# One line of steps for a transformer block, and exponentials taken before the row maximum is complete

## The chip, the cores and the metric

The kernel runs on one Trainium2 chip, on its 8 cores. Every core works on two of the 16 sequences by itself; no core talks to another. The metric is the device time in microseconds of the slowest core. Five engines appear in the text: TensorE (PE, matrix products; PEld is its weight load), VectorE (DVE), ScalarE (ACT), GpSimd (POOL) and SyncE (SP), whose queue here issues transfers. PSUM is the memory that the matrix products write, in 8 banks of 512 float32 columns; SBUF is the working memory.

## The reference

For each sequence x of 2048 tokens by 1024 channels, one block adds attention and a gated mix to the input:

```python
xn = _layernorm(x)                       # over the 1024 channels, no weights
K, Q, V = jnp.split(xn @ W_kqv.T, 3, axis=-1)      # 16 heads of 64
Q, K = _rope(Q, pos, THETA), _rope(K, pos, THETA)
scores = jnp.einsum('bhqd,bhkd->bhqk', Q, K) / 8   # causal mask
attn = softmax(scores) @ V @ W_o.T
xr = mu_r * xn + (1.0 - mu_r) * xn_prev            # xn_prev: one token earlier
xk = mu_k * xn + (1.0 - mu_k) * xn_prev
ffn = sigmoid(xr @ W_r.T) * (square(relu(xk @ W_k.T)) @ W_v.T)
y = x + attn + ffn
```

## The kernel before, in words

A core handles its two sequences in 8 blocks of 512 tokens (b is 0 to 7, and J = b % 4 is the block's place in its sequence). Channels lie on the 128 partitions and tokens along the free dimension. Each block passes through separate phases, and every engine's program is written by hand in the same order of phases; semaphores are the only coupling.

- `wo(b - 1)`: the output projection of the block before, 8 groups of 8 matmuls of 512 columns (line 429).
- `kqv(b)`: 16 such groups for K and Q (line 444), then V, 128 matmuls of 256 columns (line 456). VectorE turns each K and Q group with the cosine and sine maps (lines 611 to 617), and between them makes the difference of neighbouring tokens and the two mixes (lines 629 and 620). The other half of the rotation, which crosses partitions, is added by accumulating transfers that GpSimd issues (line 310, `pt<-pt`), and SyncE's queue then copies the results to their places (line 246, `ktil<-pt`; line 253, `qdup<-pt`). TensorE's next work needs these copies.
- `stage(b)`: 64 attention units, each one head by 128 query tokens, against 512J + 128 to 512J + 512 keys. One unit takes scores (TensorE, lines 467 to 472), the negated row maximum (VectorE, line 653), exponentials with their sum (ScalarE, line 735), a transposing transfer of the result to the layout that the product with V wants (SyncE's queue, line 266, `pt<-pbuf`), and the product with V (line 513) some steps later. In J = 3, where a unit has up to 2048 keys, the scores come in two parts. VectorE takes the maximum of the first (line 658), then in one pass negates the second and finds the minimum over both (line 663), and only then ScalarE exponentiates the first part (line 739) and the second (line 741), both with the final maximum. Three slots of the probability buffer `pbuf` turn in J = 3, four in J = 2, six in J = 0 and 1.
- In the same 64 steps TensorE does the 24 groups of the gated mix (line 490; W_r, W_k, W_v), in quarters of two matmuls, and near the end of a stage the two sums of the next block's layer normalization (lines 405 and 412). VectorE centres and scales a whole block in two instructions (lines 582 and 592). GpSimd squares x (line 326), squares the activated keys (line 339), finishes the sigmoid (line 336) and spreads the reciprocals (line 347).

Weights are rounded to bfloat16 once: GpSimd issues 28 transfers that cast 512 KB each into a scratch tensor `wtmp` (line 302), and SyncE's queue loads them into five buffers as they are needed, 28 loads a block (line 231). A step here is one turn of the loop over `st`; a group is the matmuls of one 128-row strip of an output.

## Time and profile before

| | |
|---|---|
| median of 3 runs | 2158.35 us (2155.96 to 2160.94) |
| profiled execution, span of the slowest core | 2173.8 us |
| spans of the 8 cores in it | 2144.8 to 2173.8 us |
| PE, DVE, ACT, POOL busy | 1444.9, 1175.5, 812.6, 371.1 us |
| transfers | 364.76 MB, mean 168 GB/s |

The page gives no device time of its own for the profiled execution; its span is 0.7% above the median of the runs. Busy time is the time in which an engine works on an instruction; matmuls are pipelined, so a busy PE need not be at its peak. The granted clock (PEclk) is the share of 2.4 GHz that TensorE was allowed: 1.0 is 2.4 GHz, and a stretch between 0.5 and 1.0 is a mixture of 1.2 and 2.4 GHz. The DMA share is the busy time of the 16 transfer engines over the stretch; it can come out above 1.

### The profile page before, as it was taken

The page shows a single profiled execution, that of the slowest core. Times are in us where ns is not written, and L with a number is a line of the kernel's source. Part 1 is how long each engine was busy: PE and PEld are TensorE (multiplying, and loading weights), DVE is VectorE, ACT ScalarE, POOL GpSimd, SP SyncE. Part 2 cuts the span into 40 slices and gives each one's busy share as a digit, 9 for nine tenths or more (in the row PEclk, how much of TensorE's full clock was granted, in tenths as well). Part 3 has the DMA queues.
Part 4 walks back from the last instruction along what each step waited for, and adds up shares of the span by engine and source line. Part 5 has one row for each costly group of instructions (what it writes and reads, how often), then busy time and mean ns, then how long its engine had stood idle before and what let it go on. Part 6 is the DMA issues. An engine that isn't in the chain of part 4 may idle for free.

```text
span 2173.8 us, 28713 instructions; the slowest of 8 cores (2144.8 to 2173.8 us)
## 1 busy us (share of the span) xinstructions
PE 1444.9 (66%) x8576; PEld 653.5 (30%) x8576; DVE 1175.5 (54%) x1632; ACT 812.6 (37%) x1568; POOL 371.1 (17%) x485
## 2 busy tenths in 40 slices
PE   4527685767577685677648777577857768566655
PEld 1312233223333233222224223322333323322222
DVE  4403463575466663666556245456746676456653
ACT  0014303641266403665421331265126640356542
POOL 4303311220111210010202130122111121001000
PEclk8768787998899786777769887899879989778777
DMA  9999968998999968888859656999789996789774
GB/s 133 194 168 167 156 179 176 181 175 159 203 181 191 172 175 178 169 151 158 145 99 247 129 118 179 197 182 181 182 193 177 192 172 175 170 149 175 139 140 105
DMA packets 716277, 364.76 MB, mean 168 GB/s; under 512 B 616784, under 2 KB 678240, under 8 KB 715104
## 3 DMA queue, kind: packets, MB, share of 16 engines
q1 hardware_dynamic: 669056, 297.89, 66.6%
q0 software_dynamic: 47072, 65.03, 19.2%
q8 instruction: 75, 1.23, 0.3%
q14 instruction: 74, 0.61, 0.1%
HBM read 184.56 MB, written 31.46 MB: 99 GB/s over the span
## 4 chain that ended last, share of the span: by engine, by line
DMA 28%; PE 27%; SPq 19%; issue 10%; DVE 8%; ACT 6%; POOL 1%; another core or an unknown queue 1%; DVEq 0%; ACTq 0%; POOLq 0%
DMA pt<-pbuf 13%; SPq L266 12%; PE ps L490 7%; DMA qdup<-pt 6%; PE ps L444 5%; PE ps L429 5%; PE ps L513 5%; DMA pt<-pt 4%; SPq L274 4%; PE ps L467 3%; DVE nm L653 2%; DMA wtmp<-wkqvt 2%; ACT pbuf L735 2%; DMA wtmp<-wrt 2%; DVE pt L614 2%
## 5 line engine op out<-in xcount | busy, mean ns | idle before, releaser
L653 DVE TENSOR_REDUCE nm<-ps 128x1 f32<-128x128 f32 (+11 forms) x384 | 389.0, 1020 | 474.9 <-PE ps L472 387.1
L467 PE MATMUL ps<-ktil,qdup 64*128 64x512 bf16 (+3 forms) x1280 | 286.7, 398 | 427.3 <-DMA qdup<-pt 181.8
L735 ACT ACTIVATE pbuf<-ps,nm 128x128 bf16<-128x128 f32 (+11 forms) x384 | 364.9, 953 | 458.7 <-DVE nm L653 333.0
L490 PE MATMUL ps<-f,wbuf 128*128 128x512 bf16 x1536 | 472.9, 425 | 47.7 <-POOL f L339 23.3
L513 PE MATMUL ps<-pt,vtok 128*64 128x256 bf16 (+2 forms) x2048 | 202.5, 340 | 186.2 <-DMA pt<-pbuf 161.0
L467 PEld LDWEIGHTS ps<-ktil,qdup 64*128 64x128 bf16 x1280 | 72.7, 96 | 719.5 <-issue 718.8
L444 PE MATMUL ps<-xn,wbuf 128*128 128x512 bf16 x1024 | 232.1, 388 | 24.7 <-DMA wbuf<-wtmp 12.5
L739 ACT ACTIVATE pbuf<-ps,nm 128x1024 bf16<-128x1024 f32 x128 | 142.5, 1113 | 244.0 <-DVE ps L663 243.4
L775 ACT ACTIVATE vtok<-ps 128x256 bf16<-128x256 f32 x128 | 49.1, 383 | 472.4 <-PE ps L456 472.4
L663 DVE TENSOR_SCALAR_CACHE_REDUCE ps<-ps,nm 128x640 f32<-128x640 f32 (+3 forms) x128 | 139.9, 1093 | 140.1 <-PE ps L467 80.0
L513 PEld LDWEIGHTS ps<-pt,vtok 128*64 128x64 bf16 x2048 | 126.0, 130 | 228.7 <-issue 216.1
L658 DVE TENSOR_REDUCE nm<-ps 128x1 f32<-128x1024 f32 x128 | 156.2, 1220 | 58.0 <-PE ps L467 57.4
L490 PEld LDWEIGHTS ps<-f,wbuf 128*128 128x128 bf16 x1536 | 117.0, 101 | 213.5 <-issue 125.3
L347 POOL CAST rb<-rec 128x256 bf16<-128x256 f32 (+1 forms) x96 | 51.6, 537 | 609.5 <-DVE rec L678 609.2
L444 PEld LDWEIGHTS ps<-xn,wbuf 128*128 128x128 bf16 x1024 | 101.2, 99 | 154.3 <-issue 36.0
L310 POOL DMA_DIRECT2D pt<-pt x128 | 100.9, 1199 | 184.3 <-DVE pt L612 104.1
L456 PE MATMUL ps<-wbuf,xn 128*128 128x256 bf16 x1024 | 116.4, 277 | 10.4 <-DMA wbuf<-wtmp 10.4
L429 PE MATMUL ps<-attn,wbuf 128*128 128x512 bf16 x512 | 120.9, 399 | 2.6 <-DVE attn L687 2.6
L741 ACT ACTIVATE pbuf<-ps,nm 128x640 bf16<-128x640 f32 (+3 forms) x128 | 121.0, 945 | 0.0
L471 PE MATMUL ps<-mtile,sel 64*128 64x128 bf16 x512 | 120.6, 236 | 0.0
L336 POOL TENSOR_SCALAR f<-tmp 128x512 bf16<-128x512 f32 x64 | 39.4, 616 | 455.3 <-ACT tmp L749 451.3
L456 PEld LDWEIGHTS ps<-wbuf,xn 128*128 128x128 bf16 x1024 | 101.7, 99 | 25.7 <-issue 11.2
(60 smaller groups left out, 1310.9 us busy)
## 6 DMA issues: line engine op xcount, KB each, us to landing
wbuf<-wtmp SPq DMA_DIRECT2D x224, 512.0 KB, 5.4
pt<-pt POOLq DMA_DIRECT2D x128, 128.0 KB, 7.3
qdup<-pt SPq DMA_DIRECT2D x32, 512.0 KB, 12.7
y<-f POOLq DMA_DIRECT2D x8, 2048.0 KB, 7.9
xn<-x POOLq DMA_DIRECT2D x8, 1024.0 KB, 13.2
ktil<-pt SPq DMA_DIRECT2D x16, 512.0 KB, 11.2
pt<-pbuf SPq DMA_TRANSPOSE x512, 4.1
f<-x POOLq DMA_DIRECT2D x16, 512.0 KB, 11.4
```

What stands on the lines that cost most here:

```text
L266: e.dma_start_transpose(out=pt_set(b, s)[:, j, 0:kext // 128, 128 * tl:128 * tl + 128], in_=p_slot(b, st)[:, 0:kext]).then_inc(d_p[(64 * b ...
L429: mm = e.matmul(bank(fco % 4), wb3[i % NSLOT][:, dc, 128 * fc2:128 * fc2 + 128], attn3[:, dc, :], start=(dc == 0), stop=(dc == CH - 1))
L444: mm = e.matmul(bank(n % 4), wb3[i % NSLOT][:, ci, 128 * fc2:128 * fc2 + 128], xn3[:, ci, 1:513], start=(ci == 0), stop=(ci == CH - 1))
L456: mm = e.matmul(bank(m % 4)[:, 0:256], xn3[:, ci, 1 + 128 * tt:129 + 128 * tt], wb3[i % NSLOT][:, ci, :], start=(ci == 0), stop=(ci == CH ...
L467: mm = e.matmul(ps[:, co:co + N], qs, kt4[r:r + 64, h, chn // 2, 0:N], start=True, stop=not D)
L490: mm = e.matmul(bank(f_bank(b, n)), wb3[i % NSLOT][:, ci, 128 * fc2:128 * fc2 + 128], rhs[:, ci, :], start=(ci == 0), stop=(ci == CH - 1))
L513: mm = e.matmul(ps[64 * j:64 * j + 64, 512 * 6 + qs:512 * 6 + qh], vt3[:, kti, 64 * (h0 + j):64 * (h0 + j) + 64], pt_set(b, s)[:, j, kti, ...
L653: e.tensor_reduce(out=nm[:, u:u + 1], in_=ps[:, co:co + kext], axis=AX.X, op=OP.max, negate=True).then_inc(v_max, 1)
L658: e.tensor_reduce(out=nm0[:, u:u + 1], in_=ps[:, c0:c0 + 1024], axis=AX.X, op=OP.max, negate=True).then_inc(v_max, 1)
L663: e.tensor_scalar(out=ps[:, c1:c1 + k1], in0=ps[:, c1:c1 + k1], scalar1=-1.0, scalar2=nm0[:, u:u + 1], op0=OP.mult, op1=OP.min, accum_out= ...
L735: e.activation(P[:, 0:kext], ps[:, co:co + kext], AF.Exp, bias=nm[:, u:u + 1], scale=1.0, accum_out=l0[:, u:u + 1]).then_inc(a_exp, 1)
L739: e.activation(P[:, 0:1024], ps[:, c0:c0 + 1024], AF.Exp, bias=nm[:, u:u + 1], scale=1.0, accum_out=l0[:, u:u + 1]).then_inc(a_exp, 1)
```

## The change

The phases are gone. All dense groups (K, Q, V, the output projection O, the three of the mix R, F, G, and the two sums S, T of the layer normalization) stand in one list, and each gets a step number on one line of 512 steps, 64 for each block. A block's K, Q and V are made at the end of the stage before and the beginning of its own, its O in the stage after. A stage so holds 58 groups (62 in the first, 38 in the last) where it held 24 and the two sums. Only the first six K, Q, V groups stand ahead of the line, and the last 8 of O behind it. In J = 2 and 3 all of these go through one PSUM bank, in J = 0 and 1 through three.

Around this list other parts are changed:

- Rotation: VectorE writes the cosine product straight to its place and the sine product to a buffer; SyncE's queue issues four transfers that exchange partitions (`swap`), GpSimd adds (`rope`, two instructions of 1024 columns per pair of heads groups), and, except in J = 0, two transfers copy Q to the other half of the partitions (`dup`).
- Layer normalization and differences: `centre`, `scale` and `dif` are 24 GpSimd instructions of 512 columns a block (VectorE shares them in the first block only). The sigmoid's addition is folded into VectorE's multiply by the gate.
- Probability slots: six of 1024 columns, so three units in J = 2 and 3. Units come in sets of four everywhere, 16 sets a stage.
- J = 3: ScalarE exponentiates the first part as soon as the first part's own maximum is known, and the second part with the running one. A third, one-column exponential `ek` gives the factor between the two, GpSimd multiplies the first 1024 columns by it (`rescale`), and the transposing transfer waits for that (`g_pk`). The reciprocal's sum gets the same factor.
- Weights: laid out by load on the host, so that a cast reads one contiguous piece; 32 casts instead of 28, since K of odd blocks has its heads in turned order. Four buffers instead of five.

```diff
-NSLOT = 5
-NP = (6, 6, 4, 3)
-NPT = (4, 2, 3, 2)
-LAG = (9, 5, 4, 3)
-DUR = (2, 4, 2, 2)
-SQSTEP = (70, 66, 62, 61)
+NW = 32
+NSLOT = 4
+NPB = 6
+NPT = 5
+NATT = 9
+LAG = (5, 5, 4, 4)
+DUR = 2
+WK = (1, 1, 2, 2)
...
+def heads_groups(b, c):
+    return [("K", b, 2 * c), ("K", b, 2 * c + 1), ("Q", b, 2 * c), ("Q", b, 2 * c + 1),
+            ("V", b, 2 * c), ("V", b, 2 * c + 1)]
+def stage_groups(b):
+    out = []
+    if b == 0:
+        for c in (1, 2, 3):
+            out += heads_groups(0, c)
+        out += eight("R", 0) + eight("F", 0, 0, 4) + [("S", 1, 0)] + eight("F", 0, 4, 8) + [("T", 1, 0)] + eight("G", 0)
+    else:
+        out += heads_groups(b, 3) + eight("O", b - 1) + eight("R", b, 0, 4)
+        if b + 1 < NBLK:
+            out += [("S", b + 1, 0)]
+        out += eight("R", b, 4, 8) + eight("F", b)
+        if b + 1 < NBLK:
+            out += [("T", b + 1, 0)]
+        out += eight("G", b)
+    if b + 1 < NBLK:
+        for c in (0, 1, 2):
+            out += heads_groups(b + 1, c)
+    return out
+def group_step(k, n):
+    return k if k < 14 else 14 + 50 * (k - 14) // (n - 14)
+PRO = [("S", 0, 0), ("T", 0, 0)] + heads_groups(0, 0)
...
+def evac_step(n):
+    return STEP[n] + DELAY[STEP[n] // 64 % NJ]
+def dense_bank(n):
+    if STEP[n] >= 0 and STEP[n] < END and (STEP[n] // 64) % NJ >= 2:
+        return 7
+    return (7, 4, 5)[n % 3]
...
+    def p_slot(b, u):
+        s = p_pos(b, u) % NPB
+        return pbuf[:][:, 1024 * s:1024 * s + 1024 * WK[b % NJ]]
...
+        def swap(b, c):
+            k = 4 * b + c
+            e.wait_ge(v_d, V_D[NUM[("Q", b, 2 * c + 1)]])
+            if k > 0:
+                e.wait_ge(g_rope, 2 * k)
+            for o in (0, 32, 64, 96):
+                e.dma_start(out=kw3[o:o + 32, :, :], in_=ks3[o ^ 32:(o ^ 32) + 32, :, :]).then_inc(d_sw, 16)
+        def dup(b, c):
+            e.wait_ge(g_rope, 2 * (4 * b + c) + 2)
+            for r in (0, 64):
+                e.dma_start(out=qd4[64 - r:128 - r, 2 * c:2 * c + 2, 1, :], in_=qd4[r:r + 64, 2 * c:2 * c + 2, 0, :]
+                            ).then_inc(d_dup, 16)
...
+        def turn(b, u):
+            h, t, tl, j = unit(u)
+            J, s, r = b % NJ, u // 4, u % 4
+            kext = 512 * J + 128 * (t + 1)
+            U = 64 * b + u
+            if J < 3:
+                e.wait_ge(a_exp, parts_before(b) + u + 1)
+            else:
+                e.wait_ge(a_exp, parts_before(b) + 2 * u + 2)
+                e.wait_ge(g_pk, 64 * (b // NJ) + u + 1)
+            if r % 2 == 0 and (r == 0 or WK[J] == 2):
+                pos = t_pos(b, s) + (r // 2 if WK[J] == 2 else 0)
+                if pos >= NPT:
+                    e.wait_ge(p_pv, 2 * t_set(pos - NPT) + 2)
+            e.dma_start_transpose(out=pt_head(b, s, j)[:, 0:kext // 128, 128 * tl:128 * tl + 128],
+                                  in_=p_slot(b, u)[:, 0:kext]).then_inc(d_p[U % NPB], 16)
...
+        def rope(b, c):
+            k = 4 * b + c
+            e.wait_ge(d_sw, 64 * (k + 1))
+            for q in range(2):
+                dst = (qd4[:, 2 * c:2 * c + 2, 0, :] if q else kt4[:, 2 * c:2 * c + 2, b % NJ, :])
+                e.tensor_tensor(out=dst, in0=dst, in1=kw3[:, 2 * q:2 * q + 2, :], op=OP.add).then_inc(g_rope, 1)
+        def rescale(b, u):
+            e.wait_ge(a_ek, 64 * (b // NJ) + u + 1)
+            P = p_slot(b, u)
+            e.tensor_scalar(out=P[:, 0:1024], in0=P[:, 0:1024], scalar1=ek[:, u:u + 1], scalar2=None, op0=OP.mult
+                            ).then_inc(g_pk, 1)
...
-        for b in range(NBLK):
-            for g in range(1, 12):
-                load(NGRP * b + g)
-            k_moves(b)
-            for g in range(12, 16):
-                load(NGRP * b + g)
-            q_moves(b)
-            load(NGRP * b + 16)
-            stage(b)
-        e.wait_ge(d_y, 16 * NBLK)
...
+        for g in range(END):
+            b, st = g // 64, g % 64
+            if 0 < g <= 64 * NBLK and (g - 1) // 64 % NJ == 3:
+                rescale((g - 1) // 64, (g - 1) % 64)
+            for S in REC_AT[g]:
+                spread(S)
+            for bb in (b, b + 1):
+        for g in range(END):
+            b, st = g // 64, g % 64
+            if g < 64 * NBLK:
+                scores(b, st, 0)
+            for S, part in PV_AT[g]:
+                pv(S, part)
+            if g < 64 * NBLK and b % NJ == 3:
+                scores(b, st, 1)
+            for n in AT[g]:
+                dense(n, 0)
+            for n in AT[g]:
+                dense(n, 1)
+        for n in range(len(DENSE) - len(EPI), len(DENSE)):
+            dense(n, 0)
...
+        for g in range(END):
+            b, st = g // 64, g % 64
+            if g < 64 * NBLK:
+                row_max(b, st)
+            for S in EV_AT[g]:
+                evac(S)
+            for n in EVAC_AT[g]:
+                if DENSE[n][0] not in ON_ACT:
+                    dense(n)
+            for S in REC_AT[g]:
+                recip(S)
+            if g < 16:
+                mix(0, g // 2, g % 2)
+            if b + 1 < NBLK:
...
+            if J < 3:
+                co = 512 * ((u % 4), 2 * (u % 2), 3 * (u % 2))[J]
+                e.activation(P[:, 0:kext], ps[:, co:co + kext], AF.Exp, bias=nm[:, u:u + 1], scale=1.0,
+                             accum_out=l0[:, u:u + 1]).then_inc(a_exp, 1)
+            else:
+                c0, c1, k1 = 1024 * (2 * u % 3), 1024 * ((2 * u + 1) % 3), kext - 1024
+                e.activation(P[:, 0:1024], ps[:, c0:c0 + 1024], AF.Exp, bias=nm0[:, u:u + 1], scale=1.0,
+                             accum_out=l0[:, u:u + 1]).then_inc(a_exp, 1)
+                e.wait_ge(v_max, parts_before(b) + 2 * u + 2)
+                e.activation(P[:, 1024:kext], ps[:, c1:c1 + k1], AF.Exp, bias=nm[:, u:u + 1], scale=-1.0,
+                             accum_out=l1[:, u:u + 1]).then_inc(a_exp, 1)
+                if b >= NJ:
+                    e.wait_ge(g_pk, 64 * (b // NJ - 1) + u + 1)
...
+        for g in range(END):
+            b, st = g // 64, g % 64
+            if g < 64 * NBLK:
+                soft(b, st)
+            for n in EVAC_AT[g]:
+                if DENSE[n][0] in ON_ACT:
+                    dense(n)
+                if DENSE[n][0] == "T":
+                    ln_rstd(DENSE[n][1])
...
```

TensorE between the stages of block 3 and block 4, before: the last product with V, then the whole of `wo` and `kqv`, then the first scores.

```order
L513 MATMUL ps<-pt,vtok 64x256 x30
L513 MATMUL ps<-pt,vtok 64x128 x2
L429 MATMUL ps<-attn,wbuf 128x512 x64
L444 MATMUL ps<-xn,wbuf 128x512 x128
L456 MATMUL ps<-wbuf,xn 128x256 x128
L467 MATMUL ps<-ktil,qdup 128x128
L471 MATMUL ps<-mtile,sel 128x128
L472 MATMUL ps<-mtile,sel 128x64
```

The same place after (lines are those of the changed kernel: 677 to 682 scores, 700 product with V, 624 and 615 dense groups).

```order
L615 MATMUL ps<-wbuf,xn 128x256 x16
L677 MATMUL ps<-ktil,qdup 128x512 x2
L700 MATMUL ps<-pt,vtok 64x256 x14
L677 MATMUL ps<-ktil,qdup 128x512 x2
L681 MATMUL ps<-mtile,sel 128x128
L682 MATMUL ps<-mtile,sel 128x64
L677 MATMUL ps<-ktil,qdup 128x128
L681 MATMUL ps<-mtile,sel 128x128
L682 MATMUL ps<-mtile,sel 128x64
L700 MATMUL ps<-pt,vtok 64x256 x12
L700 MATMUL ps<-pt,vtok 64x128 x2
L624 MATMUL ps<-xn,wbuf 128x512 x8
```

The 320 dense matmuls in a row are gone; the first scores of block 4 follow the last of block 3 with nothing between them, and one dense group stands in each step.

GpSimd at the beginning of the stage of block 3, before (355 adds x, 364 stores y, 310 the rotation's transfers, 318 loads x, 336 the sigmoid, 347 the reciprocals).

```order
L355 DMA f<-x 128x2048 x2
L347 CAST rb<-rec 128x256 x3
L364 DMA y<-f 128x4096
L310 DMA pt<-pt 32x2048 x16
L318 DMA xn<-x 128x8x512
L336 TENSOR_SCALAR f<-tmp 128x512 x4
L347 CAST rb<-rec 128x512
L336 TENSOR_SCALAR f<-tmp 128x512 x3
```

GpSimd within the stage of block 3, after (487 is `rescale`, 452 squares x, 494 spreads reciprocals, 331 is `centre`).

```order
L487 TENSOR_SCALAR pbuf<-pbuf,ek 128x1024
L452 TENSOR_TENSOR swp<-xn 128x512 x2
L487 TENSOR_SCALAR pbuf<-pbuf,ek 128x1024 x2
L494 CAST rb<-rec 128x256
L487 TENSOR_SCALAR pbuf<-pbuf,ek 128x1024 x3
L331 TENSOR_TENSOR xn<-xn,mean 128x512 x2
L487 TENSOR_SCALAR pbuf<-pbuf,ek 128x1024
L494 CAST rb<-rec 128x256
```

Every step of a J = 3 stage now has one instruction of 1024 columns on GpSimd, and up to two of 512 columns of other work queue ahead of the next one.

## Rows read from the trace of the kernel before

**Rows 1.** The page: span, and busy time of three engines

```profile
span 2173.8 us, 28713 instructions; the slowest of 8 cores (2144.8 to 2173.8 us)
PE 1444.9 (66%) x8576; PEld 653.5 (30%) x8576; DVE 1175.5 (54%) x1632; ACT 812.6 (37%) x1568; POOL 371.1 (17%) x485
```

**Rows 2.** Chain of waits between blocks 4 and 5: start us, us, what

```profile
1542.84 12.46 PE ps L429 x57
1555.30 15.71 PE ps L444 x72
...
1587.51 12.64 DMA pt<-pt
...
1602.22 14.98 DMA qdup<-pt
```

**Rows 3.** Busy by stretch: PE, PEld, DVE, ACT, POOL; then PEclk, DMA share, GB/s

```profile
1207.00:1326.00 119.00, 88.05 (x463) 33.73 (x461) 49.82 (x92) 48.90 (x148) 27.74 (x34) 0.83 0.58 120
...
1405.00:1542.00 137.00, 101.54 (x599) 37.51 (x594) 86.17 (x93) 77.56 (x148) 28.21 (x34) 0.89 0.92 166
1542.00:1588.00 46.00, 45.44 (x233) 22.53 (x232) 36.09 (x63) 1.85 (x5) 12.04 (x17) 1.00 0.80 216
...
1619.00:1805.00 186.00, 125.33 (x870) 57.68 (x870) 119.79 (x109) 105.57 (x148) 29.18 (x42) 0.85 0.90 167
...
1883.00:2149.00 266.00, 165.64 (x1047) 68.28 (x1048) 157.00 (x243) 146.12 (x271) 21.37 (x34) 0.74 0.78 145
```

**Rows 4.** Groups by shape: busy us, mean ns of one, idle before

```profile
L658 DVE TENSOR_REDUCE nm<-ps 128x1 f32<-128x1024 f32 x128 | 156.2, 1220 | 58.0 <-PE ps L467 57.4
L739 ACT ACTIVATE pbuf<-ps,nm 128x1024 bf16<-128x1024 f32 x128 | 142.5, 1113 | 244.0 <-DVE ps L663 243.4
...
L620 DVE SCALAR_TENSOR_TENSOR f<-f,mu2s,xn 128x512 bf16<-128x512 bf16 x128 | 90.6, 746 | 0.0
...
L339 POOL TENSOR_TENSOR f<-f 128x512 bf16<-128x512 bf16 x64 | 66.5, 1040 | 247.9 <-ACT f L751 247.9
...
L614 DVE SCALAR_TENSOR_TENSOR pt<-ps,mapblk 128x512 bf16<-128x512 f32 x64 | 43.9, 686 | 16.8 <-DMA mu2s<-mu 13.1 <-PE ps L444 2.8
...
L336 POOL TENSOR_SCALAR f<-tmp 128x512 bf16<-128x512 f32 x64 | 39.4, 616 | 455.3 <-ACT tmp L749 451.3 <-DVE rec L678 3.9
...
L582 DVE TENSOR_TENSOR xn<-xn,f 128x4096 bf16<-128x4096 bf16 x8 | 36.4, 4548 | 5.0 <-POOL f L326 5.0
```

**Rows 5.** The page: the second pass of VectorE and ScalarE in J = 3

```profile
L663 DVE TENSOR_SCALAR_CACHE_REDUCE ps<-ps,nm 128x640 f32<-128x640 f32 (+3 forms) x128 | 139.9, 1093 | 140.1 <-PE ps L467 80.0
...
L741 ACT ACTIVATE pbuf<-ps,nm 128x640 bf16<-128x640 f32 (+3 forms) x128 | 121.0, 945 | 0.0
```

**Rows 6.** SyncE's queue, line 266, block 4 and block 7: ns min/median/max

```profile
L266 SPq DMA_TRANSPOSE pt<-pbuf x64: 1092/1176/4117, 1208.2 to 1322.4; - x64
...
L266 SPq DMA_TRANSPOSE pt<-pbuf x64: 1319/1628/9103, 1883.8 to 2140.9; - x64
DMA to landing us min/median/max: 3.8/4.4/12.2
```

**Rows 7.** Line 302, casts issued in the first 20 us

```profile
L302 POOL DMA_DIRECT2D wtmp<-wkqvt x8: 912/1342/1778, 2.6 to 7.8; - x8
DMA to landing us min/median/max: 17.5/37.9/60.5
```

**Rows 8.** The page: transfer queues, packets, MB, share of 16 engines

```profile
q1 hardware_dynamic: 669056, 297.89, 66.6%
q0 software_dynamic: 47072, 65.03, 19.2%
```

**Rows 9.** The page: issues by line, KB each, median us to landing

```profile
pt<-pt POOLq DMA_DIRECT2D x128, 128.0 KB, 7.3
qdup<-pt SPq DMA_DIRECT2D x32, 512.0 KB, 12.7
...
ktil<-pt SPq DMA_DIRECT2D x16, 512.0 KB, 11.2
```

1015 lines of the change are left out of this document (507 added, 508 removed).

## The prediction

> **What bounds the kernel now.** I read busy shares first, then the chain of waits, then busy time by stretch, then instruction durations, SyncE's queue and the transfers. No engine is full: PE is busy 66% of the span, DVE 54%, ACT 37%, POOL 17% [rows 1]. The chain shows one large hole per block. Between blocks 4 and 5 the output projection begins at 1542.84 us; K and Q, then V, follow; the last rotation transfer takes 12.64 us and the copies of Q 14.98 us, and only at 1617.2 us can scores begin [rows 2]. That is 74.4 us without attention, 7 times in the kernel: 521 us. Inside the attention stages the loads are also far from full [rows 3]: PE is busy 88 of 119 us in J = 0, 102 of 137 in J = 1, 125 of 186 in J = 2, 166 of 266 in J = 3. There each unit goes round a loop of scores, maximum, exponential, free bank. In J = 3 ScalarE idles 243.4 us in front of its first exponential for VectorE's second pass [rows 4].
>
> **What PE must do.** 72 dense matmuls of 512 columns took 15.71 us at a granted clock of 1.00, so 218 ns each, 0.426 ns a column [rows 2, 3]. The 58 groups of a full stage are 58 x 8 x 0.218 = 101 us (38 in the last: 66 us). Attention adds, from the loops, 53,248 + 65,536 J columns (scores 20,480 + 32,768 J, as much again for the product with V, masks 12,288): 23, 51, 79, 106 us for J = 0 to 3. So PE needs 124, 152, 180, 208 us a stage at 2.4 GHz, and 173 us in the last. The dense stretch ran at 1.00, the mixed stages at 0.83 to 0.89 and J = 3 at 0.74 [rows 3]; the new stages have PE busy most of the time, so I take 0.95: 131, 160, 190, 219 and 182 us.
>
> **What the others must do.** VectorE: the stage's busy time now [rows 3] plus what moves into it: 32 rotation halves at 0.69 us (22), 8 additions of O (5.5), 16 mixes at 0.746 (12) [rows 4] gives 90, 126, 160 and 197 us, less up to 9 us of centring and scaling that leave where they were inside. SyncE's queue: 64 transposes at 1.18 us in J = 0 and 1.63 in J = 3 [rows 6], in between for the others, 16 small ones at about the shortest of these, some 52 other issues (28 loads, 16 exchanges, 8 copies) at an estimated half of one: about 128, 137, 151, 160 us. ScalarE: 146 us in J = 3 [rows 3], with the factors and V some 175. GpSimd: 24 instructions for the normalization and differences, 8 squares at 1.04 us [rows 4], 8 rotation additions of 1024 columns at twice that (17), and 8 us of small ones: near 60 us plus transfers' issues; in J = 3 also 64 rescales. The trace has no rescale. The nearest rows are 0.616 us for one input and 512 columns, and 1.04 us for two inputs [rows 4]. Its bounds are 0.6 us and 2.1 us; I take 1.2, twice the one-input row, since it has one input: 77 us. So GpSimd is below 150 us of some 250.
>
> Here a rule speaks against the change. A whole-block centring on VectorE is 4.55 us, 0.57 us per 512 columns, while GpSimd's two-input instruction is 1.04 [rows 4]. The Trainium skill (GPSIMD Engine Reference, Engine selection) says to keep elementwise work of two inputs on VectorE, as GpSimd is about twice as slow; the rows agree, at 1.8 times. By that rule alone 16 such instructions a block cost GpSimd 17 us where VectorE paid 9. The Trainium skill (SBUF — State Buffer, Who interferes with whom) adds that a VectorE tensor_tensor with both inputs in SBUF and a reading GpSimd instruction lock each other out for an instruction; here that would touch 16 mixes a block, at most 12 us of GpSimd's time. No row shows such a wait. Neither changes the sum, because GpSimd has the room.
>
> **J = 3, the early exponential.** The first exponential now waits for 1.22 us of VectorE instead of 1.22 + 1.09 [rows 4, 5], and banks come free that much sooner. What is late next is the slot: of three slots of `pbuf`, one is held through first exponential 1.11, second 0.95, the sum reads and the factor 0.6 (an estimate, two thirds of the 0.95 us pass), rescale 1.2, SyncE's turn, and 4.4 us to landing [rows 4 to 6], with a microsecond of queueing on GpSimd and one on SyncE: 10.3 us, 3.4 us a step. Behind a waiting rescale stand GpSimd's normalization, rotation additions (4 us in a row) and reciprocals; behind a waiting transpose all of SyncE's loads; and TensorE's product with V four steps later waits for both. VectorE needs 3.0, PE 3.4 us a step. Three nearly equal loops do not overlap perfectly; I take 4.0 us, 255 us a stage, against 4.16 now.
>
> **The sum.** For the others I take PE's need and a tenth on top: J = 0: 148 us (now 119, with 34 groups of 1.745 us less, 59 us; so half of that is absorbed), J = 1: 175, J = 2: 210, last stage 243. The tenth is a choice. None would be the dense stretch; today's stages stand 1.35 to 1.6 times above their PE time, but they have less to fill their waits with. The beginning goes by casts: the first 8 land within 60.5 us of the first issue at 2.6 us, 7.2 us each [rows 7]. Attention begins after about six, near 65 us. The first stage cannot end before the cast of the last weight that it uses, the 27th, 194 us; with the loads beside them I take 215 us for beginning and stage 0. The end is a last product with V, 8 groups (14 us), and the store: 35 us, against the 25 us that follow the last product now.
>
> 215 + 175 + 210 + 255 + 148 + 175 + 210 + 243 + 35 = 1666 us of span, against 2173.8 us [rows 1], 508 less. As the span of the profiled execution lies 0.7% above the median of the runs, I forecast 1666 x 0.993 = 1655 us.
>
> Bounds: with PE never waiting at 0.95 and the beginning at its 200, the sum is 200 + 160 + 190 + 219 + 131 + 160 + 190 + 182 + 25 = 1457. With no part of the added 59 us absorbed in J = 0 to 2 and J = 3 at 266 + 59, it is 215 + 196 + 245 + 325 + 178 + 196 + 245 + 290 + 35 = 1925. The range stays within these two.
>
> **Rivals.**
> 1. Transfers become the bound. Their engines are busy 66.6 + 19.2% of the span, 1448 + 417 us [rows 8]. The rotation now moves 16.8 MB of accumulations and 25.2 of copies [rows 9]; after it is 16.8 and 6.3 in the hardware queue. So 1438 + about 321 = 1759 us of the same work remain. J = 1 runs at a share of 0.92 and the copies' stretches higher; against it stands that in J = 3 the median landing, 4.4 us, is near the shortest, 3.8 [rows 6], so the share counts waiting too. At a share of 0.97 this gives 1813 us.
> 2. The clock stays at 0.85 in the mixed stages, as in J = 0 to 2 today [rows 3]. The stages other than J = 3 and the last then grow by 0.95/0.85, 12% of 918 us: 1655 + 108 = 1763 us. For it speaks that every mixed stage has such a clock, against it that it is lowest where PE idles most.
> 3. Nearly all is absorbed: half-way from the forecast to the lower bound, about 1550 us. The dense groups give every wait something to do; against it stands that TensorE works strictly in order, and that one bank carries all dense groups in J = 2 and 3.
> 4. Slower than before: three slots in J = 2 and 3. If a transpose queues behind loads and exchanges and lands in L us, a step costs (5.9 + L)/3 in J = 3 and (2.2 + L)/3 in J = 2, 128 steps each, beside 748 us for all else. At L = 13 that is 806 + 649 + 748 = 2203, or 2188 us; it decides from L = 12.7. The longest landing in block 7 is 12.2, but the median is 4.4 [rows 6].
> 5. The early exponential does nothing, because the factor and GpSimd's rescale give its time back: J = 3 at today's 4.16 plus 1.2 for the rescale, 343 us instead of 255 and 243: 1666 + 188 = 1854, or 1841 us.
>
> **Chances.** Forecast 0.52 (its own range 1590 to 1740), rival 1 0.15, rival 2 0.09, rival 3 0.13, rival 4 0.03, rival 5 0.08. The range 1560 to 1850 leaves out half of rival 3, rival 4 and the upper tail of rivals 1 and 5, some 0.17. A difference under 0.2% is what a measurement of this kernel cannot tell from none. Faster 0.96, same 0.01, slower 0.03.
>
> **What would show it.** Right: no stretch of more than 10 us without scores after the first; PE busy near 85% at a clock over 0.9; 64 J = 3 steps in 240 to 270 us, with the first exponential waiting for the first part's maximum only; rescale near 1.2 us; attention's start near 65 us. Wrong: a DMA share near 1 with landings twice today's (rival 1); PEclk of 0.85 in J = 1 (rival 2); ScalarE waiting for `pt<-pbuf` in J = 2 and 3 (rivals 4, 5); GpSimd's queue over 80% busy. The forecast falls if the stage in J = 1 is not near 175 us, as two of those carry its plainest step.

## The result and the profile after

The changed kernel takes 1921.16 us (median of 3 runs, 1919.21 to 1926.56) against 2158.35: a ratio of 0.891 (0.8887 to 0.8933), faster by 237 us. The forecast was 1655 us, 503 us less, in a range of 1560 to 1850. The sign came out as forecast, the time did not: it lies above the range, and of the expected gain less than half is there. Some executions ran a few per cent longer, with the cores of one half of the chip or of both at a lower granted clock: the ratios and their intervals leave these out, the medians of runs do not.

The page of the changed kernel, busy times and the shares in 40 slices; they answer to [rows 1]:

```profile
span 1919.2 us, 31421 instructions; the slowest of 8 cores (1900.9 to 1919.2 us)
PE 1390.7 (72%) x8832; PEld 651.1 (34%) x8832; DVE 1117.2 (58%) x1641; ACT 824.4 (43%) x1632; POOL 971.7 (51%) x775
POOL 7114453462233424799966454345233422778862
PEclk7688789898989899899787899989999998887877
DMA  9799997999999998988987968899999899998995
q1 hardware_dynamic: 657792, 295.81, 76.3%
q0 software_dynamic: 18976, 50.35, 17.2%
```

GpSimd went from 371.1 to 971.7 us busy, and in two places of the span it is nearly full: those are the J = 3 stages. The same cut by stages (from the first row maximum of one stage to that of the next; the first row is the beginning, the last the end after the last row maximum) answers to [rows 3]. Columns: stretch, length, busy time and count of PE, PEld, DVE, ACT and POOL, granted clock, DMA share, GB/s.

```profile
0.00:92.00 92.00, 21.66 (x84) 9.45 (x85) 20.56 (x30) 3.73 (x5) 40.25 (x53) 0.69 0.88 131
92.00:318.00 226.00, 158.00 (x869) 72.28 (x867) 94.88 (x184) 54.88 (x157) 87.50 (x92) 0.83 0.95 165
318.00:498.00 180.00, 152.71 (x993) 72.07 (x993) 113.52 (x164) 83.19 (x160) 75.19 (x77) 0.94 1.04 205
498.00:734.00 236.00, 180.22 (x1199) 86.02 (x1197) 148.15 (x163) 108.44 (x154) 74.89 (x77) 0.93 1.00 196
734.00:1041.00 307.00, 212.76 (x1381) 98.12 (x1377) 213.10 (x321) 166.95 (x347) 252.92 (x140) 0.86 0.88 174
1041.00:1209.00 168.00, 142.60 (x854) 66.76 (x851) 83.25 (x167) 54.39 (x156) 78.22 (x78) 0.94 0.79 169
1209.00:1390.00 181.00, 155.04 (x999) 72.55 (x999) 114.26 (x165) 82.74 (x159) 75.37 (x77) 0.93 1.07 211
1390.00:1619.00 229.00, 177.05 (x1197) 84.88 (x1195) 147.89 (x164) 108.47 (x154) 75.40 (x77) 0.95 1.00 200
1619.00:1877.00 258.00, 172.01 (x1156) 78.68 (x1156) 172.07 (x274) 157.61 (x332) 201.65 (x97) 0.83 0.91 175
1877.00:1919.00 42.00, 18.68 (x114) 10.27 (x114) 9.47 (x18) 4.01 (x10) 10.32 (x9) 0.76 0.47 109
```

Against the forecast's terms, in us:

| term | forecast | measured | miss |
|---|---|---|---|
| beginning and first stage | 215 | 318 | +103 |
| J = 1, two stages | 350 | 361 | +11 |
| J = 2, two stages | 420 | 465 | +45 |
| J = 3, first | 255 | 307 | +52 |
| J = 0, second | 148 | 168 | +20 |
| J = 3, last | 243 | 258 | +15 |
| end | 35 | 42 | +7 |
| span | 1666 | 1919 | +253 |

So the phases' holes are gone, as said, and J = 1 is close in its time. Two places carry most of the miss: the beginning with its stage, and J = 3 with GpSimd 82% busy. The rescale, by the page (line, engine, operation, count, busy, mean ns, idle before), and what SyncE's queue and ScalarE waited for between 734 and 1041 us (total, times, longest):

```profile
L487 POOL TENSOR_SCALAR pbuf<-pbuf,ek 128x1024 bf16<-128x1024 bf16 x128 | 369.0, 2902 | 47.6 <-ACT ek L886 45.8
L468 POOL TENSOR_TENSOR ktil<-ktil,swp 128x1024 bf16<-128x1024 bf16 x32 | 67.8, 2119 | 288.6 <-DMA swp<-swp 288.6
SPq L383 <- POOL pbuf L487: 87.7, 41, 7.9
ACT pbuf L878 <- DMA pt<-pbuf: 84.3, 32, 9.2
```

One rescale takes 2.90 us, more than the two-input instruction of equal size (2.12 us). The transposes wait for it 41 times in this stage, and ScalarE's first exponential then waits for a slot: the loop of `pbuf` slots, longer by GpSimd.

The chain of waits of the beginning (start, length, what); "wbuf<-wtmp" is a weight load, "swp<-swp" the exchange of the rotation:

```profile
4.83 15.07 DMA wtmp<-wall
...
19.98 33.32 DMA wbuf<-wtmp
...
53.53 6.30 PE ps L624 x16
59.83 14.85 another core or an unknown queue
...
82.25 0.62 SPq L366
...
84.17 2.54 DMA swp<-swp
...
91.18 0.26 PE ps L677
```

The first load, issued at 19.98 us, lands after 33 us, and the second, issued at 24.3 us, after 50: the 14.85 us of the chain are TensorE's wait for it. The median load of the whole kernel takes 4.7. Eight casts of 512 KB had been issued when the first load was. But so had eight in the kernel before, where the first two loads landed after 10 us. The times to landing of the first two loads, in the kernel before and in the changed one:

```profile
DMA to landing us min/median/max: 10.4/10.5/10.6
DMA to landing us min/median/max: 33.3/41.8/50.3
```

First scores come at 91 us instead of the forecast 65.

### The profile page after: what moved, and what is told of

Its sections match the earlier page's. It is cut to its first block, busy times and chain, and to the rows that moved or that the text cites. A ratio compares the mean times of both kernels' runs of the same rounds, so it can differ in the third digit from the quotient of the medians.

```text
span 1919.2 us, 31421 instructions; the slowest of 8 cores (1900.9 to 1919.2 us)
## 1 busy us (share of the span) xinstructions
PE 1390.7 (72%) x8832; PEld 651.1 (34%) x8832; DVE 1117.2 (58%) x1641; ACT 824.4 (43%) x1632; POOL 971.7 (51%) x775
## 2 busy tenths in 40 slices
DMA packets 676935, 348.16 MB, mean 181 GB/s; under 512 B 618896, under 2 KB 633248, under 8 KB 676256
## 4 chain that ended last, share of the span: by engine, by line
PE 24%; SPq 23%; DMA 18%; issue 11%; DVE 10%; POOL 9%; ACT 3%; another core or an unknown queue 1%; DVEq 0%; ACTq 0%; POOLq 0%
PE ps L624 17%; SPq L388 14%; DMA rr<-rb 6%; DMA pt<-pbuf 6%; POOL pbuf L487 6%; DMA swp<-swp 4%; DVE nm L789 4%; SPq L366 3%; PE ps L677 3%; SPq L395 2%; PE ps L700 2%; SPq L348 2%; DMA wbuf<-wtmp 2%; DVE ktil L755 1%; ACT pbuf L874 1%
## 5 line engine op out<-in xcount | busy, mean ns | idle before, releaser
L487 POOL TENSOR_SCALAR pbuf<-pbuf,ek 128x1024 bf16<-128x1024 bf16 x128 | 369.0, 2902 | 47.6 <-ACT ek L886 45.8
L677 PE MATMUL ps<-ktil,qdup 64*128 64x512 bf16 (+3 forms) x1280 | 260.5, 370 | 165.4 <-ACT pbuf L878 109.4
L624 PE MATMUL ps<-xn,wbuf 128*128 128x512 bf16 x1024 | 279.6, 421 | 110.4 <-DMA wbuf<-wtmp 48.7
L624 PE MATMUL ps<-xr,wbuf 128*128 128x512 bf16 x1024 | 278.4, 421 | 43.7 <-POOL xr L472 14.5
L700 PE MATMUL ps<-pt,vtok 128*64 128x256 bf16 (+1 forms) x2304 | 180.7, 286 | 123.8 <-DMA pt<-pbuf 92.6
L494 POOL CAST rb<-rec 128x256 bf16<-128x256 f32 x128 | 61.7, 482 | 411.5 <-DVE rec L817 411.1
L468 POOL TENSOR_TENSOR ktil<-ktil,swp 128x1024 bf16<-128x1024 bf16 x32 | 67.8, 2119 | 288.6 <-DMA swp<-swp 288.6
L826 DVE TENSOR_TENSOR attn<-ps,rr 128x256 bf16<-128x256 f32 x128 | 53.6, 418 | 179.6 <-DMA rr<-rb 174.2
L624 PEld LDWEIGHTS ps<-xr,wbuf 128*128 128x128 bf16 x1024 | 97.5, 105 | 174.4 <-issue 92.3
L615 PE MATMUL ps<-wbuf,xn 128*128 128x256 bf16 x1024 | 130.1, 283 | 23.6 <-ACT vtok L903 11.9
L624 PE MATMUL ps<-attn,wbuf 128*128 128x512 bf16 x512 | 133.8, 410 | 16.9 <-DVE rt L767 11.2
L624 PE MATMUL ps<-xk,wbuf 128*128 128x512 bf16 x512 | 131.6, 403 | 14.4 <-ACT xr L898 11.8
```

The source lines that it names most:

```text
L487: e.tensor_scalar(out=P[:, 0:1024], in0=P[:, 0:1024], scalar1=ek[:, u:u + 1], scalar2=None, op0=OP.mult).then_inc(g_pk, 1)
L615: mm = e.matmul(out[:, 256 * half:256 * half + 256], xn3[:, ci, 1 + 128 * tt:129 + 128 * tt], w3[:, ci, :], start=(ci == 0), stop=(ci == C ...
L624: mm = e.matmul(out, w3[:, m, 128 * (x % 2):128 * (x % 2) + 128], rhs, start=f, stop=l)
L677: mm = e.matmul(ps[:, co:co + N], qd4[r:r + 64, h // 2, chn % 2, 128 * t:128 * t + 128], kt4[r:r + 64, h // 2, chn, 0:N], start=True, stop ...
L700: mm = e.matmul(ps[64 * j:64 * j + 64, 512 * 6 + qs:512 * 6 + 256], vt3[:, kti, 64 * (h0 + j):64 * (h0 + j) + 64], pt_head(b, s, j)[:, kti ...
```

## The experiments

Stage times below are medians over the 8 cores, in us. For the changed kernel they are: first scores at 91, then 226, 179, 232, 306 for blocks 0 to 3, 165, 181, 230, 257 for blocks 4 to 7, end 43. Ratios are to the kernel before, run on the same chip. Of each edit only the lines that matter are shown, with `...` or a remark in brackets for what is left out. My theory was that GpSimd's rescale makes J = 3 long, and that the casts' transfers make the first stage long; the rivals were that the three slots alone or all transfers together do it.

### J = 3: the factor and who applies it

**No early exponential.** The first exponential waits for the final maximum and uses it; no factor, no rescale.

```
-            e.wait_ge(v_max, ... (u + 1 if J < 3 else 2 * u + 1))
+            e.wait_ge(v_max, ... (u + 1 if J < 3 else 2 * u + 2))
-                e.activation(P[:, 0:1024], ..., bias=nm0[:, u:u + 1], ...
+                e.activation(P[:, 0:1024], ..., bias=nm[:, u:u + 1], ...
-            rescale(...)   (and the factor, its waits and g_pk)
```

> The changed kernel with J = 3 put back to the final maximum: both exponentials wait for the second pass, no factor, no rescale. Theory A (the rescale, 2.84 us each on GpSimd, sets the J = 3 stages): the stages drop from 307 and 258 us to about 265 and 225, total 1921 - 75 = 1846 us. Rival B (the early exponential is worth its price; without it the wait of some 1 us per unit comes back): stages stay within 10 us, total 1910 to 1990. Rival C (transfers or TensorE set J = 3): no change beyond 10 us.

Measured: 1903.85 us, ratio 0.8711 (0.8639 to 0.8783), which is 43 us less than the changed kernel by the ratios; J = 3 281 and 246 us, block 4 156. The stages are shorter than rival B had them and longer than theory A's 265 and 225. The early exponential as built is worse than none: 25 and 11 us of J = 3, and 9 behind it.

**Early exponential, no rescale.** The rescale and every wait for it are left out, so the first part of each J = 3 row keeps the first part's maximum.

> The changed kernel with the early exponential and the factor, but without the rescale itself (the first 1024 columns keep the scale of their own maximum, so part of the softmax is left out), and the transpose does not wait for it. Theory A: the J = 3 stages drop to 235 to 250 us, total about 1800. Rival C: no more than 20 us in total. The difference to the run with the final maximum is what the early exponential is worth by itself: A expects 20 to 50 us.

Measured: 1845.08 us, ratio 0.851 (0.8465 to 0.8554); J = 3 268 and 220, above the 235 to 250 expected in the first, and block 4 159. So the rescale costs 38 and 37 us, and the early exponential by itself is worth 13 and 26 against the final maximum.

**The rescale on VectorE**, one step later in its order, in place of GpSimd.

```
         def rescale(b, u):      (now in VectorE's program, called from row_max for u - 1)
             e.wait_ge(a_ek, 64 * (b // NJ) + u + 1)
             e.tensor_scalar(out=P[:, 0:1024], in0=P[:, 0:1024], scalar1=ek[:, u:u + 1], ...)
```

> The rescale moved to VectorE, between its two passes of the next unit. If VectorE takes 0.3 to 0.6 us for 1024 bfloat16 columns, theory A expects 1815 to 1850 us; if it takes 1.1 us, VectorE comes to some 285 us a stage and the time stays near 1900. Rival C: no change.

Measured: 1868.01 us, ratio 0.8632 (0.8597 to 0.8667); J = 3 283 and 231. The trace of this kernel, the same instruction on the other engine, and its first J = 3 stage:

```profile
L783 DVE TENSOR_SCALAR pbuf<-pbuf,ek 128x1024 bf16<-128x1024 bf16 x128 | 75.8, 593 | 24.9 <-ACT ek L894 24.8
739.00:1020.00 281.00, 198.74 (x1381) 94.66 (x1378) 233.13 (x386) 169.63 (x348) 77.31 (x77) 0.92 0.96 190
```

The instruction takes a fifth of its time on GpSimd; VectorE is now 83% busy there, and 23 and 26 us come back. The whole is 18 us above the 1815 to 1850 us expected for such a duration: 15 and 11 us of the cost stay.

**Half a rescale on GpSimd** (512 of 1024 columns; the rest stays unscaled), and **the rescale as a two-input product** with the factor broadcast:

```
-            e.tensor_scalar(out=P[:, 0:1024], in0=P[:, 0:1024], scalar1=ek[:, u:u + 1], ...)
+            e.tensor_scalar(out=P[:, 0:512], in0=P[:, 0:512], scalar1=ek[:, u:u + 1], ...)
and
+            e.tensor_tensor(out=P[:, 0:1024], in0=P[:, 0:1024],
+                            in1=ek[:, u:u + 1].broadcast_to([128, 1024]), op=OP.mult)
```

> GpSimd rescales only the first 512 of the 1024 columns (the other 512 keep the scale of their own maximum, so part of the softmax is left out). If its time goes by columns, the instruction falls from 2.84 to near 1.45 us, close to the 1.2 us that the prediction took. Theory A: the J = 3 stages come to within 10 us of those without any rescale (267 and 218 us), total 1850 to 1870: a rescale of the predicted size would have been nearly free. Rival (any wait for GpSimd costs, whatever its length): about half-way or worse, 1885 and up.

> The rescale as a two-input product with the factor repeated along the columns, still on GpSimd. By the rotation's additions, 2.12 us for 1024 columns, it should take 2.1 instead of 2.84 us. Theory A: between the changed kernel and the half rescale, J = 3 stages about 285 and 238 us, total 1880 to 1895. Rival: no change, since GpSimd is still in the chain.

Their rows, of the half and of the two-input form:

```profile
L487 POOL TENSOR_SCALAR pbuf<-pbuf,ek 128x512 bf16<-128x512 bf16 x128 | 202.8, 1585 | 137.2 <-ACT ek L886 136.7
```

```profile
L487 POOL TENSOR_TENSOR pbuf<-pbuf,ek 128x1024 bf16<-128x1024 bf16 x128 | 245.3, 1918 | 111.4 <-ACT ek L886 107.5
```

Measured: 1891.39 us, ratio 0.8741 (0.8695 to 0.8788), J = 3 286 and 238; and 1899.59 us, ratio 0.8793 (0.8765 to 0.882), J = 3 295 and 243. With no rescale at 268 and 220 and the full one at 306 and 257 this is a dose row: 0, 1.59, 1.92, 2.90 us a rescale give 268, 286, 295, 306. The half rescale was expected to be nearly free and costs 18 us in each stage, about half of the full one, as its rival said; the two-input form came 10 and 5 us above its expected 285 and 238. The same work in another form of instruction takes a third less time.

### The beginning and the first stage

**12 casts instead of 32.** All loads read one of the first 12 cast weights; 20 casts are left out (the values are those of other weights).

```
+WMAP = {w: CASTS[i % 12] for i, w in enumerate(CASTS)}
-            for k in range(12, NW):      (cast(k) in steps 0 to 38)
```

> Only the first 12 weight pieces are cast and the later loads read those (wrong weights, same loads); 20 of the 32 casts are left out. Theory D (the casts, by their traffic, stretch stage 0): stage 0 drops from 226 us to about that of block 4, 168 to 185, total 1921 - 45 = 1875 us. Rival E (stage 0 is slow by cold start and waits of its own order): under 10 us. The 92 us before the first scores stay in either case.

Measured: 1863.0 us, ratio 0.8636 (0.8562 to 0.871). First scores at 91 as in the changed kernel, the stage behind them 169 instead of 226, all others unchanged, as theory D said. The stage in this kernel:

```profile
92.00:260.00 168.00, 149.34 (x856) 70.81 (x867) 97.72 (x184) 54.75 (x156) 79.30 (x74) 0.94 0.73 159
```

So 20 casts cost 57 us of the first stage, and without them the clock there is 0.94 instead of 0.83. They do it by crowding, not by landing too late: SyncE's queue waits for no cast in the first stage of the changed kernel. There TensorE's longest waits are for small transfers and what follows them (the first three lines, 92 to 318 us); the median transpose lands after 6.7 us, and after 3.6 with 12 casts (the last two lines). The 23.6 us are one wait, for VectorE's product with the reciprocals, whose transfer (`rr<-rb`) took 29.3 us to land. With 12 casts TensorE is idle for 19 us of the stage instead of 68.

```profile
PE ps L700 <- DMA pt<-pbuf: 25.6, 3, 13.2
PE ps L700 <- DVE attn L826: 23.6, 1, 23.6
PE ps L624 <- DVE ktil L755: 16.5, 3, 11.3
...
pt<-pbuf SPq DMA_TRANSPOSE x62, 6.7
...
pt<-pbuf SPq DMA_TRANSPOSE x62, 3.6
```

**Casts in two pieces** each (256 KB), **later casts** (casts 4 to 12 wait until three loads have landed, behind GpSimd's share of the first centring), and **casts ordered by need, in halves, with the rescale on VectorE** (casts 7 to 12, k = 6 to 11, stand behind the first rotation addition):

```
+            for i in range(2):
+                e.dma_start(out=wtmp_h[w][:, 1024 * i:...], in_=w_h[w][:, 1024 * i:...]).then_inc(d_cast[w], 16)
and
+        for i in range(3):
+            e.wait_ge(d_w[i], 16)
         for k in range(3, 6):
             cast(k)
and
-        for k in range(3, 8):
+        for k in range(3, 6):
             ...
         rope(0, 0)
+        for k in range(6, 12):
+            cast(k)
```

> The changed kernel with each of the 32 casts issued as two transfers of 1024 columns a row instead of one contiguous piece. Theory F (the contiguous cast makes a few very large pieces, behind which loads, exchanges and transposes of stage 0 wait in the transfer engines): stage 0 drops by 20 to 40 us from 226, total near 1890. Rival G (it is the amount that counts, not the piece): within 8 us. Slower by more would say that the pieces cost by their number.

> Casts 3 to 11 are issued only when the loads of the first three weight pieces have landed. Theory F2 (the first load, 33 us from issue to landing, waits behind the five casts issued 2.5 us before it): the first scores come at 55 to 65 us instead of 92, but stage 0 then waits for later casts, so the total gains 0 to 20 us. Rival: the first load waits for its own cast; nothing moves.

> As the one before, with casts 6 to 11 issued behind the first rotation addition, so that the first loads and exchanges have only six casts beside them. Theory D (stage 0 goes by the transfers' total, not by their order): first scores at 55 to 65 us, stage 1 begins at the same time as before within 8 us, total 1850 to 1865. Rival: the whole 10 us earlier start is kept, total 1845.

Measured: halves 1913.61 us, ratio 0.8829 (0.8785 to 0.8873), first scores at 71, first stage 232. Late casts 1927.02 us, 0.8897 (0.8852 to 0.8941), 94 and 222: there the first three loads landed within 5 to 11 us, but the exchange of 4 x 128 KB, issued from 51.1 us on, then took 34 us each to land, with six casts not yet landed, and the first scores were not early. Casts in order 1860.94 us, 0.8609 (0.858 to 0.8638), 62 and 244. Theory F missed, as the stage with halves is not shorter but 6 us longer. What the halves gave is the start: the first two loads land after 13.3 and 12.4 us, with the same casts issued around them, so it was mostly the contiguous form of the casts that held the loads up. Beginning and first stage together are 317 us in the changed kernel and 303, 316 and 306 in these three. Of the 20 us of earlier start the halves keep 14, and of the 29 us the casts in order keep 11, which is what theory D of that run expected. The first stage of the kernel with halves:

```profile
71.00:303.00 232.00, 163.27 (x884) 73.99 (x883) 95.61 (x184) 56.99 (x160) 96.57 (x109) 0.83 1.01 169
```

### All transfers, SyncE's queue, and J = 2

**A quarter of each weight load** (512 of 2048 columns of the buffer, after the first four; the rest of a buffer keeps older weights), and **loads issued by ScalarE** instead of SyncE's queue:

```
+            q = 2048 if i < NSLOT else 512
+            e.dma_start(out=wbuf[sl][:, 0:q], in_=wtmp_h[w][:, 0:q]).then_inc(d_w[sl], 16)
and
-                if STEP[LAST_OF[i - NSLOT]] == g:
+                if STEP[LAST_OF[i - NSLOT]] == g and g < 64:      (SyncE's program)
+                if STEP[LAST_OF[i - NSLOT]] == g and g >= 64:     (ScalarE's program, behind its work of the step)
```

> Every weight load after the first four brings only a quarter of its columns, so 220 of 224 loads move 128 KB instead of 512 KB (the rest of the buffer is stale, so the products are wrong). Theory H (transfers are a second bound in the stages with a DMA share near 1, J = 1 and J = 2): J = 1 drops from 180 to 160 us, J = 2 from 233 to 205, total 1921 - 120 = 1800. Rival I (TensorE and the chain of waits set these stages, the share only counts waiting packets): under 5 us a stage, total above 1885.

> From block 1 on, the weight loads are issued by ScalarE's queue instead of SyncE's (28 a block, some 0.5 us each, with their wait for TensorE). Theory J (SyncE's queue, about 125 of 168 us in the J = 0 stage, paces J = 0 and J = 1): these stages drop by 8 to 12 us each, total 1880 to 1900. Rival K (it does not): within 5 us, or slower, because ScalarE's exponentials queue behind the wait.

Measured: quarter loads 1873.12 us, ratio 0.8647 (0.8582 to 0.8712), every full stage 2 to 11 us shorter with 261.65 MB moved instead of 348.16. Neither theory had that size: J = 1 falls by 7 and 4 us, J = 2 by 8 and 9. Loads on ScalarE 1989.72 us, ratio 0.9186 (0.9144 to 0.9228), 4 to 13 us slower in every stage from J = 1 of the first sequence on, as rival K said. Whether exponentials stand behind a load's wait for its buffer, or behind the 0.33 us that issuing each of the loads takes there, is not separated. So 87 MB less gives 48 us over the whole span; no stage stands on the bytes of the loads alone. The number of packets is the same in both kernels, 676935, so this run says nothing of a bound by packets, most of which are not of the loads.

**J = 2**, three kernels. TensorE's waits there in the changed kernel (498 to 734 us) are mostly for the evacuation of the one dense bank, 45 of 56 us. The five largest:

```profile
PE ps L624 <- DVE ktil L755: 9.6, 8, 2.5
PE ps L624 <- DVE rt L763: 8.7, 3, 7.8
PE ps L677 <- ACT pbuf L874: 8.0, 8, 3.8
PE ps L624 <- DVE rt L767: 5.2, 3, 2.6
PE ps L624 <- DVE qdup L759: 3.4, 4, 1.2
```

```
(hold)     e.tensor_tensor(out=ks3[:, i, :], in0=cmap, in1=smap, ...)   ahead of   e.wait_ge(p_d, n + 1)
(maximum)  in_=ps[:, co:co + (512 if J == 2 else kext)]
(exp)      kx = 512 if J == 2 and u >= 8 else kext
```

> Edit: in the J = 2 stages the sine product of each K and Q group is taken of the two maps in SBUF, and written before VectorE waits for TensorE's group; only the cosine product still reads the bank. So this kernel's K and Q of those stages are not the reference's (the sine part is left out); VectorE's count of instructions is the same, but the one bank of the dense groups is held about 0.6 us less for each of 24 groups a stage. Theory A (J = 2 took 231 us instead of the forecast 210 because all dense groups share one bank, and TensorE waits for its evacuation): J = 2 stages fall by 24 x 0.6 = 14 us at most, to about 218 to 224 us each, the whole by 16 to 28 us, other stages unchanged. Theory B (J = 2 is set by VectorE's and ScalarE's total work, the bank's waits are cover): VectorE's work is equal, so J = 2 stays at 229 to 233 us and the whole within 4 us of the changed kernel. Theory C (granted clock of TensorE sets it): also unchanged.

> Edit: in the J = 2 stages the row maximum is taken over the first 512 columns alone, instead of up to 1536. So the maximum is not the row's, and the softmax there is shifted by another number; all later work is there. VectorE's maxima took 99.3 us of a J = 2 stage in the changed kernel; at 0.65 us each they take 42: 57 us less work on VectorE, and each dense group's evacuation on VectorE starts up to 1.1 us sooner. Shortening the bank's hold alone moved J = 2 by nothing (231 and 230 us). Theory D (TensorE waits for VectorE's turn: its maximum stands ahead of the evacuation, and scores' loop of maximum and exponential): J = 2 falls from 231 to 215 or below, each of two, the whole by 30 us or more. Theory C (TensorE's own work with its weight loads, and the transfers, set it): at most 5 us less a stage.

> Edit: in the J = 2 stages ScalarE exponentiates only the first 512 columns of each unit (from the ninth unit of a stage on); the other columns of the slot keep older values, so the output is not the reference's, and all later work is there. ScalarE's exponentials took 87 us of a J = 2 stage; at about 0.75 us each some 48, so 35 us or more less, VectorE's work unchanged, and the two score slots come free 0.4 to 0.8 us sooner each. Theory D (VectorE's turn): J = 2 falls by 5 us at most from 231. Theory E (the loop of scores, maximum, exponential over two score slots sets it): J = 2 falls by 15 us or more, as a unit's loop becomes some 0.6 us shorter for two units in flight, 56 x 0.6 / 2 = 17 us. Theory C (TensorE's own work, transfers): no change.

Measured: shorter hold 1923.17 us, ratio 0.8933 (0.8835 to 0.9031), J = 2 230 and 231. Shorter maximum 1916.61 us, 0.8836 (0.8719 to 0.8952), J = 2 219 and 222. Shorter exponential 1911.46 us, 0.8856 (0.8787 to 0.8924), J = 2 223 and 224. The three stretches, in that order:

```profile
494.00:722.00 228.00, 178.60 (x1199) 85.90 (x1197) 149.46 (x163) 108.47 (x154) 77.80 (x77) 0.94 1.03 201
```

```profile
512.00:734.00 222.00, 176.29 (x1171) 85.85 (x1191) 93.20 (x164) 109.31 (x155) 75.45 (x77) 0.92 1.05 206
```

```profile
503.00:731.00 228.00, 181.08 (x1202) 86.61 (x1201) 148.15 (x164) 71.38 (x155) 75.37 (x77) 0.93 1.05 200
```

For K and Q the length of the hold is not it. Its dose was smaller than the expectation says: only the 16 K and Q groups of a stage have a sine product, not 24 (which counts V), so 10 us at most were to be had, and the stages moved by 2 and 1 us, one of them up. The hold of the other 42 groups was not shortened. 55 us less work on VectorE gives 13 and 8 us, 37 us less on ScalarE 9 and 6, a quarter of the load bytes 8 and 9: each expected cause moves the stage a little and none brings 210. Theories D and E each named one cause, and both failed on its size.

### A version faster than both

Cast halves and the rescale on VectorE together:

> The rescale on VectorE and the casts in halves together. If the two gains (54 us and 8 us) add, 1860 us; the first scores come at 69 us, but stage 0 still goes by the casts.

Measured: 1857.96 us, ratio 0.8602 (0.8564 to 0.864), first scores at 72, first stage 231, J = 3 286 and 231. That is 63 us less than the changed kernel, or 3.5% by the ratios, and the two gains add as expected. The version with the casts in order (1860.94) cannot be told from it.

## Why the prediction was wrong

Its first claim held in the main: the seven holes of 74 us are gone, though one stretch of 28 us without scores stands in the first stage (from 185 us), where none was to be over 10. TensorE is busy 85 or 86% of the stages of J = 1 and of block 4, as forecast, but 76 or 77% in J = 2 and 67 to 70% in the first stage and in J = 3. J = 1, called the plainest step, came at 180 and 181 instead of 175. The clock there is 0.93 to 0.95 as assumed; rival 2 (0.85 everywhere) is out, and where 0.83 and 0.86 stand, TensorE waits, and without the waits (12 casts; no rescale) it is 0.94 and 0.93.

**The step "215 us for beginning and stage 0" failed, by 103 us.** It counted the casts one behind another, 7.2 us each from [rows 7], as a floor of 194 us under the stage, and added 21 us for everything else. The 7.2 is itself misread: 60.5 us is a time from issue to landing, and the prediction took the time of the first issue off it; with the last of the eight issued at 7.8 us they had landed by 68.3 us, 8.2 us each. In the changed kernel the 12 casts issued ahead (the last at 36.1 us, the longest of its four 40.1 us to landing) had landed by about 76 us, 6 us each, and nothing in the first stage waited for a later one, so the floor was not what set the time. Three things were missed.

- First scores came at 91, not 65 (+26). The change makes each cast one contiguous piece, which the prediction put at nothing; the first two loads then landed after 33 and 50 us instead of 10, and the casts in halves take 20 of the 26 us away.
- The casts slow the stage's own work: 57 us, by the kernel with 12 casts. The step counted when casts land, not how long what is issued beside them waits.
- What is left of the 76 us that the stage took over its 150 is 19 us. Block 4, the other J = 0 stage, misses by as much without any casts (168 for 148), but the two need not be one thing: the first stage has four groups more, and 5 to 9 us of block 4 go away where no rescale on GpSimd stands ahead of it.

26 + 57 + 19 is 102.

**The step "rescale 1.2 us, 64 of them in GpSimd's room" failed.** It took 2.90 us, outside its own bounds of 0.6 and 2.1. The row it was scaled from, 0.616 us, has a constant as its factor, f32 input and 512 columns. The half rescale of 512 columns still takes 1.59 us, so the count of columns is not it; whether the factor per partition or the bfloat16 input is, no run separates. GpSimd was to be under 150 us of 250 in J = 3; it was 253 of 307, over the 80% that the prediction had named as a sign against itself. The Trainium skill (GPSIMD Engine Reference, Engine selection) says that GpSimd is about twice as slow as VectorE on two inputs and near line rate on one; on two inputs the rows agree, 1.8 times in the prediction. On one input they differ: one input with a factor per partition takes 2.90 us on GpSimd and 0.59 on VectorE, 4.9 times, more than the two-input form's 1.92 on GpSimd. The measurement decides. Of the 52 us that the first J = 3 stage was over, 38 go away with the rescale left out; at the forecast 1.2 us the dose row gives, between 268 and 286, about 282. So of the 51 us (by the medians) 24 are the size of that term, and 27 were in the step "I take 4.0 us", which is 4.4 us at a rescale of 1.2, and 4.2 with none. That PE's, VectorE's and the slots' loops overlap less well than taken is the likely reading; no run separates them. In the last stage the same reading gives about 234, under the forecast 243. That 243 has no working: PE's 182 and a tenth is 200. So its small miss of 15 us is luck: by the prediction's own rule it would have been 58.

**Rival 5 had the right mechanism for J = 3.** Factor and rescale take back more than the early exponential gives: 281 and 246 us with the final maximum, 306 and 257 as built, and its sign showed, 84.3 us of ScalarE's waits for `pt<-pbuf` in the first of these stages. Its price was wrong, 343 us a stage: it put the rescale at 1.2 us, but added it to every old step of 4.16 us as if nothing overlapped. It was given 0.08. Its 1841 and rival 1's 1813 are both below the measured 1921, since neither held the beginning's miss.

**Rival 1, transfers as the bound,** is half true. Its sign was a share near 1 with landings twice those of before. The share is 1.00 to 1.07 in J = 1 and J = 2, but the median transpose lands after 4.6 us, as against 4.4 [rows 6]:

```profile
pt<-pbuf SPq DMA_TRANSPOSE x512, 4.6
```

With 87 MB less J = 1 falls by 7 and 4 us and J = 2 by 8 and 9. A share of 1 here is not a bound by the bytes of the loads; that it counts waiting too is the prediction's reading and was not tested. Only in the first stage do the runs show the transfers to set much of the time, 57 us of 226. **Rivals 3 and 4** fell: J = 1 and J = 2 did not absorb everything, and the transposes did not wait 12.7 us.

**"A tenth on top of PE's need" came near in J = 1 by luck, and was too small in J = 2.** Busy and idle time of TensorE in the stages can be set against it (its busy time is modelled, so these are rough). In J = 1 PE was busy 153 and 155 us, where the need was put at 160, and idle 27 and 26, where the tenth gave 15: two errors that nearly cancel. In J = 2 it was busy 180 and 177 for a need of 190, and idle 56 and 52 for 20. In block 4 it was busy 143 for a need of 131 and idle 25 for 17, so 12 of the 20 us are in the need and 8 in the waits. (The 148 us there is not by the tenth, which gives 144, but by "half of that is absorbed".)

For J = 0 the largest wait is named: TensorE before the product with V, for a transpose that itself stood behind others (block 4, 1041 to 1209 us).

```profile
PE ps L700 <- DMA pt<-pbuf: 17.3, 4, 9.3
PE ps L700 <- DVE attn L826: 4.1, 2, 2.2
```

That this wait is the cause in J = 0 is read from the trace and not tested by a run, except that block 4 falls to between 156 and 160 us where the stage ahead leaves no rescale behind on GpSimd. In J = 2 what stays open is how the three partial causes (VectorE 13, ScalarE 9, bytes 8 us) share the 21 us; whether they add was not tried, nor was a second dense bank, for which PSUM has no room in J = 2.

## What to carry to other kernels

Price a new instruction by a row of the same engine, type, count of columns and kind of factor, and where there is none put the slowest row of that size above the guess. The early exponential by itself was worth 13 and 26 us a stage; a rescale of 1.2 us would have left about none and 12 of that, by the dose row, and 2.90 us turned it into a loss of 25 and 11. Large casting transfers issued ahead can hold up every small one behind them, and one contiguous piece each does so more than two halves: in a start-up issue first what the first work waits for, keep the pieces small, and expect to give a part of the earlier start back in the next stage. Do not price the waits as a flat tenth of the busiest engine's need: here they were 17 or 18% of its busy time in J = 1 and 30% in J = 2, where all dense groups share one bank.
